# Two constants of a graph-attention kernel, written by GpSimd ahead of its first gather instead of by VectorE

### What does this kernel compute?

```python
h = relu(layernorm(x))                                   # [6250, 128]
h_src, h_dst = h @ W_src.T, h @ W_dst.T                  # per node, 4 heads
e_src, e_dst = sum(h_src * attn_src), sum(h_dst * attn_dst)
a  = edge_softmax(leaky_relu(e_src[src] + e_dst[dst]), dst)
h_neigh = segment_sum(a * h_src[src], dst)
h_edge  = X_edge @ W_edge.T                              # [100000, 128]
a2 = edge_softmax(leaky_relu(sum(h_edge * attn_edge) + e_dst[dst]), dst)
h_edge_agg = segment_sum(a2 * h_edge, dst)
return x + h_dst + h_neigh + h_edge_agg
```

### What was edited?

GpSimd writes `iota_col` by a cast of its own index ramp, and `carry_hot` by a multiplication of the identity matrix, read twice, by zero. Both come behind the identity matrix and ahead of the first raw gather, behind waits on GpSimd's own earlier operations. VectorE's clear of `carry_hot` and its cast to `iota_col` are dropped. The count of ten constants stays.

```diff
@@ block.gpsimd
             g_.affine_select(out=ident[:, :], in_=ident[:, :], compare_op=ALU.not_equal, fill=1.0, base=0,
                              pattern=[[-1, P]], channel_multiplier=1).then_inc(S["ident_done"], 1)
+            g_.wait_ge(S["iota_done"], 2)
+            g_.tensor_copy(iota_col[:, :], iota_ci[:, :]).then_inc(S["consts_done"], 1)
+            g_.wait_ge(S["ident_done"], 1)
+            g_.tensor_scalar(carry_hot[:, :, :], bc(ident[:, :], 1, 2), 0.0, None, ALU.mult).then_inc(S["consts_done"], 1)
@@ block.vector
             v.memset(eps[:, 1:2], 0.0).then_inc(S["eps_set"], 1)
-            v.memset(carry_hot[:, :, :], 0.0).then_inc(S["consts_done"], 1)
             v.memset(agg_sb[:, 1, :], 0.0).then_inc(S["consts_done"], 1)
...
             v.wait_ge(S["iota_done"], 2)
             v.tensor_copy(steps_ps, iota_i[:, :]).then_inc(S["consts_done"], 1)
-            v.tensor_copy(iota_col[:, :], iota_ci[:, :]).then_inc(S["consts_done"], 1)
             v.wait_ge(S["ident_done"], 1)
```

### Where does the old version spend its time?

How to read it: one execution, slowest core, us unless ns; L and a number is a source line. 1 busy time by engine, 2 the same in 40 slices (tenths; PEclk the granted TensorE clock), 3 DMA queues, 4 the chain that set the end, 5 groups by cost and what they waited for, 6 DMA issues and landing times.

```text
span 1035.5 us, 21782 instructions
## 1 busy us (share of the span) xinstructions
PE 901.8 (87%) x5608; PEld 752.1 (73%) x5608; DVE 795.4 (77%) x2162; ACT 346.8 (33%) x794; POOL 758.9 (73%) x800
## 2 busy tenths in 40 slices
PE   6889899999888979998898899888889889978896
PEld 5787787877667767776776777777677767767684
DVE  7887788888677767777776777777677777867875
ACT  6832243333323323332332333233233323323240
POOL 6677777777777777777777777777777777777760
PEclk9999999999999998999999999999999989999999
DMA  9779454545444544544454454445445444534420
GB/s 263 218 198 311 129 165 116 171 114 166 122 113 123 164 115 115 161 123 115 123 163 115 116 155 129 115 122 163 115 118 156 128 115 121 166 113 118 117 67 16
DMA packets 116172, 143.74 MB, mean 139 GB/s; under 512 B 39856, under 2 KB 97072, under 8 KB 109872
## 3 DMA queue, kind: packets, MB, share of 16 engines
q1 hardware_dynamic: 90688, 88.99, 27.3%
q0 software_dynamic: 25024, 54.42, 21.5%
q10 hardware_dynamic: 432, 0.00, 0.0%
HBM read 126.87 MB, written 16.46 MB: 138 GB/s over the span
## 4 chain that ended last, share of the span: by engine, by line
POOL 58%; issue 21%; PE 10%; DVE 6%; SPq 2%; DMA 2%; ACT 0%; POOLq 0%; DVEq 0%; ACTq 0%
POOL rows L516 57%; PE agg_ps L659 3%; PE proj_ps L613 2%; SPq L398 1%; SPq L397 1%; PE turn_ps L563 1%; PE proj_ps L574 1%; PE turn_ps L601 1%; PE agg_ps L574 1%; PE agg_ps L584 1%; DVE msg L1129 1%; DVE msg L1126 1%; POOL normal L506 1%; DMA xn<-x 0%; DMA base_rows<-base 0%
## 5 line engine op out<-in xcount | busy, mean ns | idle before, releaser
L516 POOL DMA_INDIRECT rows<-table,idx x762 | 729.8, 958 | 232.2 <-issue 231.0
L659 PE MATMUL agg_ps<-msg,hot_memory 128*128 128x264 f32 x1568 | 419.0, 408 | 0.9 <-DVE xn L1158 0.6
L659 PEld LDWEIGHTS agg_ps<-msg,hot_memory 128*128 128x128 f32 x1568 | 294.8, 201 | 45.2 <-DVE xn L1158 0.8
L613 PE MATMUL proj_ps<-w_edge_t,xe 128*128 128x132 f32 x1568 | 271.9, 310 | 0.2 <-ACT turned L802 0.2
L613 PEld LDWEIGHTS proj_ps<-w_edge_t,xe 128*128 128x128 f32 x1568 | 240.6, 191 | 13.0 <-ACT turned L802 0.5
L802 ACT ACTIVATE turned<-turn_ps 128x512 bf16<-128x512 f32 x196 | 116.9, 597 | 372.1 <-PE turn_ps L601 371.6
L813 ACT ACTIVATE he<-proj_ps 128x432 f32<-128x432 f32 (+1 forms) x294 | 138.9, 490 | 104.7 <-PE proj_ps L614 102.7
L614 PE MATMUL proj_ps<-window,turned 128*128 128x12 bf16 x784 | 134.1, 171 | 0.0
L601 PE MATMUL turn_ps<-ident,hot_memory 128*128 128x128 f32 x784 | 126.6, 285 | 0.0
L974 DVE TENSOR_TENSOR hot_memory<-wt_ps,rel 128x1024 f32<-128x1024 f32 x98 | 119.3, 1219 | 0.1
L1129 DVE TENSOR_TENSOR msg<-he,wt_ps 128x1024 f32<-128x1024 f32 x98 | 119.1, 1215 | 0.0
(11 more groups left out here) (132 smaller groups left out, 850.5 us busy)
## 6 DMA issues: line engine op xcount, KB each, us to landing
xe<-edge SPq DMA_DIRECT2D x49, 1024.0 KB
rows<-table,idx POOLq DMA_INDIRECT x762
runs<-dst_runs SPq DMA_DIRECT2D x49, 192.0 KB
base_rows<-base SPq DMA_DIRECT2D x98, 64.0 KB
out<-result SPq DMA_DIRECT2D x98, 64.0 KB
table<-hot_memory SPq DMA_DIRECT2D x12, 272.0 KB
xn<-x SPq DMA_DIRECT2D x6, 512.0 KB, 7.8
base<-xn SPq DMA_DIRECT2D x3, 1024.0 KB
```

Of the source, the lines that this page charges most:

```text
L516: g_.indirect_dma_start(out=rows[:, q, t, :], out_offset=None, in_=table[:, :], in_offset=bass.IndirectOffsetOnAxis(ap=idx[:, q, t:t + 1], ...
L613: pe.matmul(proj_ps[n % 2][:, o:o + ROW], xe[:, q, t, :], w_edge_t[:, :], start=True, stop=True)
L659: pe.matmul(agg_ps[s][:, 0:G * GC], hot[:, q, t, :], msg[:, t, :, :].rearrange("p g k -> p (g k)"), start=(t == s * HALF), stop=False)
```

### What were the times without the change?

| | before |
|---|---|
| median of 3 runs | 1039.59 us (1037.82 to 1039.99) |
| profiled execution, its own time | 1037.37 us |
| its span in the trace | 1035.5 us |
| TensorE matmul busy | 901.8 us (87%) |
| VectorE busy | 795.4 us (77%) |
| GpSimd busy | 758.9 us (73%) |
| ScalarE busy | 346.8 us (33%) |
| chain that ended last | POOL 58%, issue 21%, PE 10%, DVE 6% |

### Faster or slower?

The kernel now needs 0.85% less time.

| | before | after |
|---|---|---|
| median | 1039.01 us (4 runs, 1037.82 to 1039.99) | 1029.91 us (4 runs, 1029.36 to 1030.32) |
| profiled execution, its own time | 1037.37 us | 1030.32 us |
| its span in the trace | 1035.5 us | 1028.5 us |

The change makes the kernel faster: the ratio of after to before is 0.9915, with a 95% interval of 0.9900 to 0.9929, about 9 us. The forecast was 1039.5 us and no change. The median before counts a fourth run, 1038.43 us, beside the three of the table ahead of the prediction.

A forecast was written before the change was run, and what follows sets the result against it. The prediction took GpSimd's 762 table gathers with gaps, 962 us back to back, to bound the kernel. Added work fitted a wait and an earlier start gave 0.1 us: 1039.59 - 0.1 = 1039.5 us, range 1037.9 to 1041.0.

The forecast's parts named there:

- What bounds the kernel: GpSimd's 762 table gathers with their gaps, 962 us of about 1036, set the end; only their start or pace counts.
- The work added on GpSimd fits into its wait for the indices: Before GpSimd's first gather from x: cast 0.2 us plus multiplication 1.6 us, together 1.8 us, fit the 2.02 us wait.
- What VectorE gives back: On VectorE, the dropped clear gives nothing; the dropped cast may start the gather stream up to 0.15 us earlier.
- The sum: Whole kernel: 1039.59 - 0.1 = 1039.5 us, no change that can be measured.
- the pace: Time per table gather with its gap on GpSimd, 1.26 us; the sum included no change to it.
- The rival: Instructions moved from VectorE to GpSimd shift both streams; table gathers with gaps 1% longer, about 1049 us; chance of slower 0.05.

### Why was the prediction wrong?

The main cause of the 9 us: in the kernel before, GpSimd ran its first tensor-scalar operation (each element combined with a constant or with one number per partition) only after its first 20 gathers. In the kernel after, the multiplication is one, and it runs ahead of them. With that order the 762 gathers from the table take 945 ns instead of 955 ns (medians), to the end of the program, and their stream sets the end: their busy time fell from 729.8 to 722.6 us. That covers the 7.0 us by which the spans of the two profiled executions differ; the other 2 us between the medians are not taken apart. Two runs pin the cause. A multiplication of 128x1 into a scratch tile, ahead of the first gather and with all constants left on VectorE, took 1030.71 us (ratio 0.9913, 0.9896 to 0.9929), with gathers of 944 ns. With the full multiplication put behind the first 20 gathers the kernel took 1038.09 us (ratio 0.9989, 0.9980 to 0.9999), with gathers of 955 ns.

- **What bounds the kernel: right.** The prediction said that the 762 gathers with their gaps, 962 us back to back, set the end, and that a change ahead of them counts only by their start or their pace. The stream went from 961.9 to 954.6 us, and the span from 1035.5 to 1028.5 us.
- **The work added on GpSimd fits into its wait for the indices: right, with one price too high.** The estimate was 0.2 us for the cast and 1.6 us for the multiplication; the trace shows 0.18 and 0.87 us. GpSimd still waits 1.16 us for the indices behind them. The estimate took the time of a normalization of 128x128, 0.79 us, and doubled it for 128x256. The normalization combines each element with two numbers per partition, the multiplication with one constant; the two have not the same price per element, and no run shows which of their differences makes it.
- **What VectorE gives back is too little to measure: right.** With VectorE's two writes moved to ScalarE, and GpSimd as before, the kernel took 1038.15 us (ratio 0.9997, 0.9988 to 1.0007). The first table gather started 0.45 us later after the change, not 0.15 us earlier; over the runs here that start lay between 43.8 and 44.7 us, in kernels with short and with long gathers alike, so this is not put down to the change. The prediction's 0.1 us for an earlier start does not show.
- **The sum: this is the step that failed.** The prediction said that a change counts by the start or the pace of the gathers. The sum then had the start alone, 0.1 us, and came to 1039.5 us and no change. It put the pace at nothing, a gather with its gap staying at 1.26 us, without a reason. That was the one term that counts: each gather became about 10 ns shorter, 762 x 10 ns or 7.6 us, and the stream measured 7.3 us less.
- **The rival named the right term with the wrong cause and sign.** It said that two instructions more on GpSimd and two fewer on VectorE might shift the streams and make each gather with its gap 1% longer. It became 0.8% shorter, and not by a shift: with two clears in the place of the cast and the multiplication the kernel took 1038.24 us (ratio 0.9998, 0.9988 to 1.0007), with gathers of 955 ns, and the kernel with VectorE's two writes on ScalarE had gathers of 955 ns as well.

The change has two operations, and they are not alike. With the cast alone ahead of the first gather, the first 20 gathers took 945 ns, and those behind the first tensor-scalar operation 952 ns (1034.87 us, ratio 0.9970, 0.9961 to 0.9980). With the multiplication alone, all took 944 ns (1029.72 us, ratio 0.9918, 0.9901 to 0.9934), and the gain is that of the whole change. So the gain is the multiplication's; the cast, which alone gives a smaller one, adds nothing to it that shows. Cast and tensor-scalar operation are the only new kinds that were tried ahead of the first gather; whether another kind would do as much stays open.

What inside GpSimd remembers this order stays open; the runs show what it depends on, not what it is. The Trainium skill (GPSIMD Engine Reference, 2.1 Instruction dispatch) says that each GpSimd instruction is run by software, which looks up a routine for its opcode. No trace here shows that lookup; the traces show that the length of one and the same gather, reading the same indices, depends on which other operations ran before it, 944 against 955 ns. The same section of the Trainium skill speaks of about 6 us for the first call of a freshly loaded routine; no such time shows here, where the first 128x1 multiplication took 0.24 us, with 0.1 us idle ahead of it. The Trainium skill (Advanced Engine Details and Errata, Sequencer Memory) lists an instruction cache of 16 KB, in lines of 256 B, for the cores of GpSimd; no run here shows whether the order is held there.

### What carries over to other kernels?

Where a stream of indirect DMAs on GpSimd sets the end, the time of one is a term of the sum like any other: compare its minimum and its median between two kernels early, since here 10 ns on each of 762 gathers came to 7.6 us. Then try a tiny operation, of the kind that GpSimd uses later, ahead of its first gather: in this kernel 0.24 us of work saved 8 to 9 us, and no other kernel was tried. And when a move between engines pays more than the moved work is worth, run each half alone, and a do-nothing twin of it, before crediting the move.

### What was not expected of the hardware?

- A gather of 128 rows on GpSimd from the table had three lengths in kernels that gather the same rows: a median of 944 or 945 ns with a tensor-scalar operation ahead of the first gather, 952 ns with a cast ahead of it and the first tensor-scalar operation behind it, and 955 ns with neither ahead of it. Each held to the end of the program, over some 950 us.
- The effect was not had later. A multiplication 28.8 us into the program, behind the first 20 gathers and ahead of 762 others, left those at 955 ns; it took 949 ns itself, and 872 ns ahead of the first gather. In the kernel with the cast alone, the gathers behind the first tensor-scalar operation, at 34.7 us, took 952 ns where those ahead of it took 945 ns; in the other kernels the gathers on the two sides of this normalization agree within 2 ns. That the operation itself made the difference was not tested apart.
- Memsets, index ramps and the operation that makes the identity matrix run ahead of the first gather in the kernel before too, where gathers take 955 ns; two memsets more changed nothing.
